# Order of TensorE's work within a softmax tick: products with the values and maximum-pass scores

## What was changed

Within a tick, the slots that are due (the products with the values, the transposes of the maxima and of the sums, the reading of the sums, the division) are listed ahead of the tick's maximum-pass slot. The exponential slot stays first. The turn of the homes stays as it was. As one list serves all engines, DVE too divides ahead of that tick's maximum.

```diff
@@ -287,12 +287,6 @@
                     slots.append(("exp", g, i))
                     if pairs[-1] == 1:
                         later(tick + WEIGH_LAG, "weigh", g, quads.index((f, kb)))
-                if tick + LEAD < NM * NG:
-                    g, j = divmod(tick + LEAD, NM)
-                    slots.append(("max", g, j))
-                    if (j + 1) % (NM // 2) == 0:
-                        slots.append(("stage", g, j // (NM // 2)))
-                        later(tick + TURN_LAG, "turn", g, j // (NM // 2))
                 for at, slot in [d for d in due if d[0] <= tick]:
                     due.remove((at, slot))
                     slots.append(slot)
@@ -300,6 +294,12 @@
                         f = HALF - 1 if slot[2] + 1 == NQ else 0
                         slots.append(("sums", slot[1], f))
                         later(tick + OUT_LAG, "outs", slot[1], f)
+                if tick + LEAD < NM * NG:
+                    g, j = divmod(tick + LEAD, NM)
+                    slots.append(("max", g, j))
+                    if (j + 1) % (NM // 2) == 0:
+                        slots.append(("stage", g, j // (NM // 2)))
+                        later(tick + TURN_LAG, "turn", g, j // (NM // 2))
                 if tick >= NE * (NG - 1) and tick - NE * (NG - 1) in AHEAD:
                     slots.append(("ahead", 0, AHEAD.index(tick - NE * (NG - 1))))
```

## The computation

```python
def _L0_attn_b_ref(x, Wq, bq, Wk, bk, Wv, bv, Wo, bo):
    b, t, e = x.shape                      # 1, 1024, 256; H = 16 heads, D = 16
    q = _rope(proj(Wq, bq))
    k = _rope(proj(Wk, bk))
    v = proj(Wv, bv)
    att = jnp.einsum('bhqd,bhkd->bhqk', q, k) / scale
    att = jnp.where(causal, att, -jnp.inf)
    att = jax.nn.softmax(att, axis=-1)
    y = jnp.einsum('bhqk,bhkd->bhqd', att, v)
    ...
    return jnp.einsum('bte,fe->btf', y, Wo) + bo
```

## The kernel as it stood

| what | value |
|---|---|
| time, median of 3 runs | 644.49 us (641.32 to 644.51) |
| profiled execution, its own time | 637.89 us |
| its span, first to last instruction | 636.0 us |
| PE busy | 565.8 us (89%) |
| DVE busy | 396.3 us (62%) |
| ACT busy | 260.4 us (41%) |
| POOL busy | 227.1 us (36%) |
| PE in 470 to 480 us | 9.05 of 10 us, granted clock 1.00 |
| DVE in 470 to 480 us | 7.51 of 10 us |
| ACT in 470 to 480 us | 6.08 of 10 us |

### Profiler output for the unedited kernel

One profiled execution on the slowest core, in us unless ns is written; L12 is line 12 of the kernel. 1 busy time (PEld: TensorE's weight loads), 2 busy tenths in 40 slices (PEclk: granted clock), 3 DMA queues, 4 the chain that ended last, 5 costly groups with the idle time before them and its releaser, 6 DMA issues.

```text
span 636.0 us, 9474 instructions
## 1 busy us (share of the span) xinstructions
PE 565.8 (89%) x2928; PEld 376.7 (59%) x2928; DVE 396.3 (62%) x843; ACT 260.4 (41%) x489; POOL 227.1 (36%) x364
## 2 busy tenths in 40 slices
PE   4799999999999999999977876898898988589995
PEld 3367676776867768677755644444343423268884
DVE  4756556465564655655347787796777750168885
ACT  4545434234243342431312333115565667434542
POOL 3607226072260631615315445002121221346652
PEclk9999999999999999999999799557999998899998
DMA  8910000000000000000300000000000000000000
GB/s 281 405 77 1 1 2 1 1 0 0 0 0 0 0 0 0 0 0 0 117 1 1 0 1 1 1 3 1 2 3 2 2 3 1 1 1 18 8 18 25
DMA packets 7693, 15.48 MB, mean 24 GB/s; under 512 B 1520, under 2 KB 4848, under 8 KB 7152
## 3 DMA queue, kind: packets, MB, share of 16 engines
q1 hardware_dynamic: 7664, 15.11, 6.6%
HBM read 13.93 MB, written 1.05 MB: 24 GB/s over the span
## 4 chain that ended last, share of the span: by engine, by line
PE 67%; DVE 11%; ACT 6%; POOL 6%; issue 5%; DMA 2%; SPq 2%; DVEq 0%; POOLq 0%; ACTq 0%
PE banks L973 9%; PE banks L879 7%; PE banks L881 7%; PE banks L880 7%; PE banks L1182 5%; PE banks L960 5%; PE banks L943 4%; ACT exps L822 4%; PE banks L962 4%; PE banks L873 4%; PE banks L951 4%; DVE max_part L1547 3%; PE banks L1163 3%; PE banks L1143 2%; PE banks L935 2%
## 5 line engine op out<-in xcount | busy, mean ns | idle before, releaser
L1547 DVE TENSOR_REDUCE max_part<-banks 128x2 f32<-128x768 f32 (+2 forms) x80 | 87.5, 1117 | 21.3 <-PE banks L1150 16.5
L822 ACT ACTIVATE exps<-banks 128x1024 f32<-128x1024 f32 (+1 forms) x80 | 72.0, 940 | 44.2 <-PE banks L1163 44.0
L701 ACT ACTIVATE gelus<-biased 128x512 f32<-128x512 f32 x64 | 40.1, 629 | 87.3 <-DVE biased L1363 86.6
L594 POOL TENSOR_SCALAR_AFFINE_SELECT exps<-exps 128x256 f32<-128x256 f32 (+1 forms) x48 | 23.4, 495 | 131.8 <-ACT exps L822 131.8
L1363 DVE TENSOR_TENSOR biased<-banks,expert_bias 128x512 f32<-128x512 f32 x64 | 44.5, 733 | 26.2 <-PE banks L881 23.8
L973 PE MATMUL banks<-wo_sb,oT 128*128 128x256 f32 x256 | 59.0, 379 | 0.0
L463 POOL TENSOR_SCALAR moe_var<-moe_mv 128x1 f32<-128x1 f32 x16 | 4.4, 276 | 145.2 <-DVE moe_mv L1259 145.2
L879 PE MATMUL banks<-expert_high,moe_xnT 128*128 128x512 f32 x128 | 54.9, 429 | 0.8 <-DVE biased L1363 0.8
L480 POOL TENSOR_TENSOR q_rot<-rot_c,rot_s 128x512 f32<-128x512 f32 x32 | 42.7, 1334 | 30.5 <-DVE rot_c L1273 28.9
L973 PEld LDWEIGHTS banks<-wo_sb,oT 128*128 128x128 f32 x256 | 47.6, 190 | 9.7 <-issue 4.3
L1143 PE MATMUL banks<-kT_all,qT_all 64*128 64x384 f32 (+3 forms) x192 | 42.6, 473 | 11.1 <-ACT exps L822 8.1
(11 more groups left out here) (158 smaller groups left out, 1176.1 us busy)
## 6 DMA issues: line engine op xcount, KB each, us to landing
wq_raw<-in_wqT SPq DMA_DIRECT2D x4, 512.0 KB, 7.5
expert_raw<-in_expert_w SPq DMA_DIRECT2D x1, 2048.0 KB, 13.2
wo_sb<-in_woT SPq DMA_DIRECT2D x1, 2048.0 KB, 16.6
wkv_raw<-in_wkvT SPq DMA_DIRECT2D x2, 512.0 KB, 4.6
intra_sb<-in_intra SPq DMA_DIRECT2D x1, 1024.0 KB, 9.0
expert_bias<-in_expert_b SPq DMA_DIRECT2D x1, 1024.0 KB, 14.0
out<-xs SPq DMA_DIRECT2D x8, 128.0 KB, 1.7
xs<-in_x SPq DMA_DIRECT2D x1, 896.0 KB, 10.8
```

Of the source, the lines that this page charges most:

```text
L822: act.activation(exps[:, e % EXPS, :, 0:n * len(pairs)], two_banks[homes["exp", g, i][0]][:, :, 0:n * len(pairs)], ACT.Exp).then_inc(exp_d ...
L1547: dve.tensor_reduce(dst, src, AX.X, ALU.max).then_inc(max_read, 1)
```

## On the chip

New time over old: 1.0124, so slower.

| | before | after |
|---|---|---|
| median of 6 runs | 643.36 us (636.21 to 644.60) | 651.83 us (646.71 to 656.56) |
| ratio, 95% interval | | 1.0124 (1.0087 to 1.0160) |
| profiled execution, its span | 637.89 us, 636.0 us | 656.56 us, 654.8 us |
| mean granted clock in it | 0.951 | 0.928 |

The kernel is slower by 1.24%, about 8 us (643.36 x 0.0124; by the interval 5.6 to 10.3).

What follows compares the result with a forecast made beforehand. A loop of waits, with neither PE nor DVE full, was taken to set the pace; 5.5 us for pairs and 1.5 for divisions, less perhaps 1, gave 6 us slower: 650.0 us, from 645.0 to 654.0.

Steps and rivals of the forecast that it cites:

- The loop of before: Ticks 0 to 55: scores, exponential, held maximum scores and product form a loop of 3.05 us per two ticks.
- The new loop: Tick pairs with a product only in the second tick: loop through DVE's reading, 3.3 us against 3.05, loss 0.25.
- The few ticks that carry products one after another come out even: Within ticks 0 to 55, the few ticks with successive products were claimed to neither gain nor lose time.
- The division ahead of DVE's reading: DVE's division, now ahead of that tick's reduction, delays the loop by some 0.3 us, five times: 1.5 us.
- Some score waits shrink, perhaps 1 us: Some waits of scores get shorter, a gain of perhaps 1 us set against the losses.
- the change acts only in ticks 0 to 55: Only where exponential and maximum pass run together, about 430 to 520 us of the span, does the change act.
- the main term: Loss of 0.25 us on each of 22 pairs whose product comes only in the second tick: 5.5 us.

## Looking back

### Why the prediction was right, and where its terms were off

A tick is one set of exponential scores and one set of maximum scores on PE, and most pairs of ticks have one product with the values, in the second. The scores of both kinds take three homes in PSUM in turn, so each set waits for the reader of the set three places earlier: maximum scores wait for the exponential on ACT, exponential scores for DVE's maximum.

The main cause of the outcome is the one the prediction named: with the product moved, the exponential scores of a pair's second tick have to wait until DVE has read the maximum scores of two ticks earlier. The old order put a product (1.00 us) between the two and so covered the reading; the new one uses the product to cover the exponential on ACT instead. At full clock a pair of ticks with one product takes 3.25 us in place of 3.05 (where no mask or transpose stands in it). With DVE reading only half of the columns the new order fell to 2.71 us per pair and to a ratio of 0.9907 to the kernel before (95%: 0.9873 to 0.9942), where the old order with the same cut stayed at 3.05 us and 0.9995 (0.9970 to 1.0020).

Point by point:

- The loop of before, through the exponential on ACT, at 3.05 us: as read; a cut in DVE's work left it unchanged.
- The new loop, forecast at 3.3 us and 0.25 us of loss: it took 3.25 us and lost 0.20. From the maximum scores' start to DVE's start it took 0.47 us where 0.54 was put, the release of PE by DVE 0.04 where 0.1 was estimated, the exponential scores 0.50 where 0.45 was. Read pair by pair over 20 ticks, the eight pairs of this kind lost 1.7 us together, between nothing and 0.41 each, so the forecast 5.5 us for 22 pairs is 4.6 by this reading.
- "The few ticks that carry products one after another come out even": they lost 0.7 us in 20 ticks, some 1.9 us in all.
- The division ahead of DVE's reading, forecast at 0.3 us each, five times: it cost next to nothing. A pair with it took 4.04 us (487.41 to 491.45, product to product). With the products alone moved ahead, the same pair of a later group took 3.45 us (511.10 to 514.55), and the difference is the transposes of the sums (0.60 us), which the division reads and which stand in the pair here. The division runs while PE makes the next maximum scores and their mask, and ends with them; DVE's reduction starts at 489.67, 0.04 us after that mask's end. In the other pair with a division (3.97 us against 3.20) 0.17 us are left beside the transposes. After (start us, us, engine, line, operation):

```profile
489.32 0.42 DVE L1572 TENSOR_TENSOR o_tok<-banks,o_den 128x256 f32<-128x256 f32 x1
...
489.35 0.28 PE L1150 MATMUL banks<-mask_bf,ident_bf 128*128 128x128 bf16 x2
...
489.67 2.36 DVE L1547 TENSOR_REDUCE max_part<-banks 128x2 f32<-128x1024 f32 x2
```

- "Some score waits shrink, perhaps 1 us": no such gain is left in the 20 ticks, which took 34.25 us against 31.90, 2.35 more.
- Missed altogether: the part with maximum scores alone. The prediction said that the change acts only in ticks 0 to 55. But the transposes of the staged maxima moved too, and there they make PE wait for DVE ahead of the next scores, twice by 1.4 us, and DVE then idles 1.2 us: the first exponential scores came 28.8 us after the first maximum scores in place of 26.3. At the second exponential scores 1.6 us of this are left, because before PE waited there for a DMA. With the transposes and the division alone moved ahead, the kernel took 644.92 us against 642.04 (ratio 1.0046, 1.0019 to 1.0072), its tick pairs stayed at 3.05 us, and this lead was 28.9 us.

The sum forecast was 6 us. The terms as read are 6.6 us in the ticks (2.35 x 56 / 20) and 1.6 ahead of them, 8.2 us; the measured 8.0 us (5.6 to 10.3) holds both sums. That the range held is in part luck: the main term was sized about right, but 1.5 us was put in for the division, of which at most some 0.5 is seen (0.17 x 56 / 20), 1 us of gain was counted against the loss, and two losses of 1.9 and 1.6 us were put at nothing.

The two parts of the change don't simply add up in the ticks. With the products alone ahead, 20 ticks took 32.36 us (0.46 more than before), with the transposes and the division alone 31.57 (0.33 less), with both 34.25 (2.35 more). So of the 2.35 us, 1.89 come only when the transposes and the division stand ahead of the maximum scores as well. The reason that the traces show is where the transposes stand: behind the maximum scores they run while DVE reads and cost nothing, ahead of them they lengthen a loop that DVE already closes. In 20 ticks those of the sums come twice (0.60 us each) and those of the maxima twice (0.26 us each), 1.7 us, and the division has 0.17.

The Trainium skill, "Perfetto Trace Analysis", section "Matmuls", says that independent matmul groups should rotate through different PSUM banks so that the evacuation of one overlaps the next group's matmuls. The traces agree, and show the limit of it: rotation covers only as much as PE has to do between the write and the return of the home. Before, that was two score sets and a product, and the matmuls of the exponential scores never waited for DVE; after, it was two score sets alone, and they waited 21 times, 12.7 us in all.

### What to carry to other kernels

Before you reorder work to fill a wait, list each buffer's return: what stands between the instruction that fills it and the one that needs it back, and which engine reads it in between. Work moved into one gap leaves another, so add up both loops; here 3.05 us became 3.25 although the wait that one saw was gone. And where one list orders all engines, look at what moves along with the intended part, and at stretches in which the intended part doesn't occur: here the transposes that moved along cost some 1.6 us ahead of the first product, and 1.7 us in each 20 ticks once DVE closed the loop.

### What was not expected of the hardware

TensorE's granted clock returned to full at different times in kernels whose work up to there was nearly the same. Every one had it at 0.50, the lower level (1.2 GHz), from 410 to 430 us. Windows of after (PE, PEld, DVE, ACT, POOL busy us and count, granted clock, DMA share, GB/s):

```profile
430.00:440.00 10.00, 9.76 (x40) 4.07 (x39) 7.48 (x7) 4.28 (x6) 2.15 (x5) 0.50 0.01 3
440.00:450.00 10.00, 9.75 (x59) 4.47 (x59) 4.16 (x8) 4.06 (x6) 1.28 (x2) 0.50 0.00 0
450.00:460.00 10.00, 8.48 (x46) 2.95 (x44) 6.23 (x8) 5.12 (x5) 0.00 (x0) 0.76 0.02 3
```

And of before:

```profile
430.00:440.00 10.00, 8.86 (x51) 4.00 (x52) 6.55 (x7) 4.25 (x7) 3.40 (x7) 0.64 0.00 0
440.00:450.00 10.00, 9.06 (x79) 4.14 (x77) 7.57 (x11) 6.50 (x9) 0.00 (x0) 1.00 0.02 3
```

Before reached the full 2.4 GHz at about 437 us, after only at about 455 us, although its PE was busier in the 20 us ahead of that (9.76 and 9.75 of 10 us). The Trainium skill, "TensorE: Matmul & The Clock Gate", section "Part 1: The HAM clock gate", says that the default is the throttled state and that activity releases it; this trace shows a stretch of 20 us with PE shown 98% busy in which it wasn't released. The new order with half the reading, whose work up to tick 0 is that of after, was at full clock at about 437 us too, so the late return doesn't follow from the order up to tick 0; its DVE reads less from tick 0 (431.8 us) on. The late return made the profiled execution of after longer. The median granted clock was 0.942 over 30 runs of before, 0.9355 over the six of after, 0.9385 with the products alone ahead, 0.9345 with the transposes and the division alone, and 0.941 and 0.940 with half the reading. No run holds the clock fixed, but runs with the same mean granted clock can be set side by side, with the caution that the kernel after ran in another series than the 30 runs of before used here. At 0.946 after took 646.71 us and before 639.16 to 641.06 (three runs), at 0.935 they took 652.48 and 644.36 (one run each): at equal clock 5.7 to 8.1 us are still there. With the transposes and the division alone, three runs at 0.937 took 644.43 to 645.33 us, and four of before 643.52 to 643.96: of its 2.9 us only some 0.5 to 1.8 are left. With the products alone, three runs at 0.942 took 643.02 to 644.19 us, and three of before 640.33 to 641.41. Why the kernel with the transposes and the division alone ahead draws a lower clock stays open.
